# Edge stage of a graph network: one tile in every eight steps is fetched row by row by SyncE

### What does this kernel compute?

```python
x_send, x_recv = x[src], x[dst]
fs = _mlp(x_send, flux_Wh, ...)            # C*2 values a node
fr = _mlp(x_recv, flux_Wh, ...)
flux_send = einsum('ecd,ed->ec', fs.reshape(n_e, c, 2), nvec)
flux_recv = einsum('ecd,ed->ec', fr.reshape(n_e, c, 2), nvec)
a_ws = _mlp((x_send + x_recv) * 0.5, a_Wh, ...)
flux = 0.5 * (flux_send + flux_recv) - 0.5 * a_ws * (x_send - x_recv)
agg = segment_sum(flux, dst, N)
out = layernorm(x + x + agg)
```

### Which lines change?

The tile that SyncE fetches comes once in eight steps in place of once in sixteen, so there are 50 of them in place of 25. Its 128 rows are spread over seven steps, 20, 20, 20, 20, 16, 16, 16 to a step, and signalled on eight semaphores in place of four. The edges' source numbers for all 50 tiles are read once at the start of the stage, multiplied by 1288 on VectorE and written to DRAM (`lone_rows_at`); SyncE reads from there the byte at which each row begins. The register loads of these offsets, and of the bases of `y_parts`, are made in one call for several values and without the runtime check of the bounds; the bases are now loaded eight at a time, in every fourth step, and the remaining ones anew in the first step of the loop. The loops of SyncE and GpSimd go by eight steps a turn instead of sixteen.

```diff
-LONE = 2 * RB
-LONE_AT = (HS - 1) % LONE
-LONE_FIRST = LONE_AT + LONE
-LONE_QUEUES = 4
+LONE_AT = (HS - 1) % RB
+LONE_FIRST = LONE_AT + RB
+LONES = (HS - LONE_FIRST + RB - 1) // RB
+LONE_QUEUES = 8
+LONE_FETCHED = (0, 20, 40, 60, 80, 96, 112, P)
...
+        def several(engine, a, most, why):
+            return nc.values_load_multi_w_load_instructions(a, engines=(engine,), min_val=0, max_val=most, skip_runtime_bounds_check_because=why)[1]
...
+            first = src[LONE_FIRST * HE:(LONE_FIRST + (LONES - 1) * RB) * HE].rearrange("(k t) -> k t", t=RB * HE)[:, 0:P]
+            sp.dma_start(lone_src[0:LONES - 1, :], first).then_inc(lone_src_in, 16)
+            sp.dma_start(lone_src[LONES - 1:LONES, :], src[(HS - 1) * HE:(HS - 1) * HE + P].rearrange("(k t) -> k t", k=1)).then_inc(lone_src_in, 16)
...
+            sp.wait_ge(lone_scaled, 1)
+            sp.dma_start(LONE, lone_bytes[:, :]).then_inc(lone_listed, 16)
...
             def list_lone(h):
-                sp.dma_start(lone_ids[:, :], src[bass.ds((h.c + LONE - 1) * HE, P)].rearrange("(o e) -> o e", o=1)).then_inc(lone_ids_in, 16)
+                n = lone_number(h)
+                if early(h, LONE_AT + 2):
+                    sp.wait_ge(lone_listed, 16)
+                    sp.sem_inc(sems["storing"], 1)
+                sp.dma_start(lone_at[:, :], LONE[bass.ds(n, 1), :]).then_inc(lone_at_in, 16)
...
-                rows_to = lambda k: 8 * k + 4 * (k > 7) + 4 * (k > 14)
-                mine = range(rows_to(turn), rows_to(turn + 1))
-                nodes = nc.values_load_multi_w_load_instructions(lone_ids[0:1, mine.start:mine.stop], engines=(mybir.EngineType.SP,),
-                                                                 min_val=0, max_val=N - 1)[1]
-                for i, node in zip(mine, nodes):
-                    sp.dma_start(lone_rows[i:i + 1, :].rearrange("o (a c) -> o a c", a=2), T5[bass.ds(node, 1), :].rearrange("o (a c) -> o a c", a=2))\
+                mine = range(LONE_FETCHED[turn], LONE_FETCHED[turn + 1])
+                begins = several(mybir.EngineType.SP, lone_at[0:1, mine.start:mine.stop], (N - 1) * 4 * W5, "node numbers of the edges' sources")
+                table = T5.rearrange("n c -> (n c)").bitcast(U8)
+                for i, begin in zip(mine, begins):
+                    sp.dma_start(row_bytes(lone_rows[i:i + 1, :]), table[bass.ds(begin, 4 * W5)].rearrange("(o a c) -> o a c", o=1, a=2))\
                         .then_inc(lone_in[i % LONE_QUEUES], 16)
...
+                    bases[:] = several(mybir.EngineType.SP, base_i[0:1, bass.ds(2 * h.c, RB)], N - 1, "bases are held at or under the last node")
+                at_turn = 2 * (h.place % 4)
+                if h.place == DONE_PEEL + RB and at_turn:
+                    bases[at_turn:] = several(mybir.EngineType.SP, base_i[0:1, bass.ds(2 * h.c, RB - at_turn)], N - 1, "bases are held at or under the last node")
                 for u in range(2):
-                    sp.dma_start(yd[:, h.b % 4, u, C:2 * C], Y3[bass.ds(base_of(sp, 2 * h.c + u) * 3, WK), :]).then_inc(yd_in[h.b % 4], 16)
+                    own_base = bases[at_turn + u]
+                    sp.dma_start(yd[:, h.b % 4, u, C:2 * C], Y3[bass.ds(own_base * 3, WK), :]).then_inc(yd_in[h.b % 4], 16)
...
-            double_turns(sp, step, HS, DONE_PEEL + 2 * RB)
+            chunks(sp, step, HS, RB, DONE_LAG + 1)
...
-                lone = h.place % LONE == LONE_AT and not early(h, LONE_FIRST)
+                lone = h.place % RB == LONE_AT and not early(h, LONE_FIRST)
...
-            double_turns(pool, step, HS, LONE_FIRST + 1)
+            chunks(pool, step, HS, RB)
...
+            dve.wait_ge(lone_src_in, 32)
+            dve.tensor_scalar(lone_bytes[:, :], lone_src[:, :], float(4 * W5), None, ALU.mult).then_inc(lone_scaled, 1)
```

More of the change, by code:

```diff
@@ L111, with __init__ @@
 CLEARS = 101
-LONE = 2 * RB
-LONE_AT = (HS - 1) % LONE
-LONE_FIRST = LONE_AT + LONE
-LONE_QUEUES = 4
-assert E - (HS - 1) * HE >= P and DONE_PEEL + 2 * RB == LONE_FIRST + 2 * LONE + 1
+LONE_AT = (HS - 1) % RB
[3 more added lines that the diff above has]
+LONE_FETCHED = (0, 20, 40, 60, 80, 96, 112, P)
+assert E - (HS - 1) * HE >= P and LONE_FIRST + (LONES - 1) * RB == HS - 1
 Z = T * C // CLEARS
 class Chunk:
-    def __init__(self, r, place, ring=NB, twice=0):
-        self.r, self.place, self.ring, self.twice = r, place, ring, twice
+    def __init__(self, r, place, ring=NB):
+        self.r, self.place, self.ring = r, place, ring
         self.c = r * ring + place
@@ L146, in chunks @@
             body(Chunk(r, peel + j, ring))
[L149 to L156, removed]
 def early(h, n):
@@ L214, in build_program @@
     ACC = scratch("node_sums", (NP, SC))
+    LONE = scratch("lone_rows_at", (LONES, P), I32)
     top = ExitStack()
@@ L259, in build_program @@
                                  fWh, fbh, fWo, fbo, flw, flb, aWh, alw, alb, ET, et, et_in)
-                edge_pass(nc, src, T5, X1, Y3, ET, et, et_in, NEAR16, BASE, BASE_F, ACC, ident, eps_col, aWh, abh, aWo, abo, cnt, alw, alb, out)
+                edge_pass(nc, src, LONE, T5, X1, Y3, ET, et, et_in, NEAR16, BASE, BASE_F, ACC, ident, eps_col, aWh, abh, aWo, abo, cnt, alw, alb, out)
             nc.all_engine_barrier()
@@ L1765, in ring_step, with edge_pass @@
     return Chunk((c - DONE_PEEL) // RB, DONE_PEEL + (c - DONE_PEEL) % RB, RB)
-def edge_pass(nc, src, T5, X1, Y3, ET, et, et_in, NEAR16, BASE, BASE_F, ACC, ident, eps_col, aWh, abh, aWo, abo, cnt, alw, alb, out):
+def edge_pass(nc, src, LONE, T5, X1, Y3, ET, et, et_in, NEAR16, BASE, BASE_F, ACC, ident, eps_col, aWh, abh, aWo, abo, cnt, alw, alb, out):
     LAG = 4
@@ L1777, in edge_pass @@
         rows = sb("rows", [P, RB, TL, W5])
-        lone_rows, lone_ids = sb("lone_rows", [P, W5]), sb("lone_ids", [1, P], I32)
+        lone_rows, lone_at = sb("lone_rows", [P, W5]), sb("lone_at", [1, P], I32)
+        lone_src, lone_bytes = sb("lone_src", [LONES, P], I32), sb("lone_bytes", [LONES, P], I32)
         near = sb("near", [WK, RB, HE], BF16)
@@ L1828, in edge_pass @@
         near_in, yd_in = ring("near_in", 2), ring("yd_in", 4)
-        lone_ids_in, lone_in, lone_placed = sem("lone_ids_in"), ring("lone_in", LONE_QUEUES), sem("lone_placed")
-        lone_number = lambda h: h.twice + (h.place - LONE_AT - 1) // LONE
+        lone_src_in, lone_scaled, lone_listed, lone_at_in, lone_placed = (
+            sem(n) for n in ("lone_src_in", "lone_scaled", "lone_listed", "lone_at_in", "lone_placed"))
+        lone_in = ring("lone_in", LONE_QUEUES)
+        lone_number = lambda h: h.r + (h.place - LONE_AT - 1) // RB
+        row_bytes = lambda a: a.bitcast(U8).rearrange("o (a c) -> o a c", a=2)
         n_loaded = 16 * (2 * (2 + 3 + 1) + 4)
@@ L1864, in _ @@
             sp.dma_start(base_f[:, :], BASE_F[0:SUBS + 2].partition_broadcast(P)).then_inc(L, 16)
+            sp.wait_ge(lone_scaled, 1)
+            sp.dma_start(LONE, lone_bytes[:, :]).then_inc(lone_listed, 16)
             sp.wait_ge(sems["base_in"], 16)
+            bases = []
             def out_of_pair(pair):
@@ L1880, in fetch_lone @@
                 if turn == 0:
-                    sp.wait_ge(lone_ids_in, 16 * (n + 1))
+                    sp.wait_ge(lone_at_in, 16 * (n + 1))
                     sp.sem_inc(sems["storing"], 1)
@@ L1904, in step @@
             def step(h):
-                lone_turn = (h.place - LONE_AT - 1) % LONE
+                turn_of_lone = (h.place - LONE_AT - 1) % RB
                 if not early(h, 4):
@@ L1908, in step @@
                     sp.sem_inc(sems["storing"], 1)
-                if lone_turn == 0 and not early(h, LONE_AT + 1):
+                if turn_of_lone == 0 and not early(h, LONE_AT + 1):
                     list_lone(h)
@@ L1936, in step @@
                 if not early(h, LONE_AT + 1):
-                    if lone_turn < LONE - 1:
-                        fetch_lone(h, lone_turn)
+                    if turn_of_lone < RB - 1:
+                        fetch_lone(h, turn_of_lone)
                     else:
                         place_lone(h)
-            double_turns(sp, step, HS, DONE_PEEL + 2 * RB)
+            chunks(sp, step, HS, RB, DONE_LAG + 1)
             tiles = lambda a: a.rearrange("(j p) c -> p j c", p=P)[:, J0:J, :]
```

### Where does the old version spend its time?

How to read it: one execution, slowest core, us unless ns; L and a number is a source line. 1 busy time by engine, 2 the same in 40 slices (tenths; PEclk the granted TensorE clock), 3 DMA queues, 4 the chain that set the end, 5 groups by cost and what they waited for, 6 DMA issues and landing times.

```text
span 7137.1 us, 176662 instructions
## 1 busy us (share of the span) xinstructions
PE 5406.3 (76%) x49929; PEld 4402.1 (62%) x50131; DVE 4861.2 (68%) x9655; ACT 2628.9 (37%) x5446; POOL 5165.2 (72%) x5041
## 2 busy tenths in 40 slices
PE   2699999999999999946666666666666666666665
PEld 2599999999999999934444444444444444444443
DVE  6899898933223555566777777777777777777776
ACT  0588888920000111123333333333333333333333
POOL 4588887847775777367777777777777777777774
PEclk6799999999999999978888888888888888888887
DMA  5333333446666777656666666666666666666664
GB/s 159 119 139 139 138 138 127 143 169 227 226 227 214 244 238 242 204 153 160 173 166 170 165 170 169 168 168 169 170 165 170 169 171 165 170 166 173 165 170 116
DMA packets 578142, 1230.55 MB, mean 172 GB/s; under 512 B 335288, under 2 KB 416189, under 8 KB 550923
## 3 DMA queue, kind: packets, MB, share of 16 engines
q0 software_dynamic: 211504, 615.59, 32.4%
q1 hardware_dynamic: 316622, 568.88, 24.0%
q10 hardware_dynamic: 49405, 38.76, 1.9%
HBM read 1020.92 MB, written 197.70 MB: 171 GB/s over the span
## 4 chain that ended last, share of the span: by engine, by line
POOL 21%; issue 13%; PE 8%; DMA 6%; SPq 6%; ACT 1%; ACTq 1%; DVE 0%; POOLq 0%; DVEq 0%
POOL edge_rows L1978 21%; DMA edge_rows<-node_table,edge_et 5%; PE edge_mp L2006 4%; SPq L1891 2%; SPq L1888 2%; PE edge_zp L2017 1%; PE edge_tp L1995 1%; SPq L1835 1%; PE edge_tp L1998 1%; ACT edge_h L2082 1%; DMA node_sums<-edge_seg 1%; PE edge_sums_ps L2032 1%; SPq L1923 1%; ACTq L1835 0%; DMA edge_et<-edges_turned 0%
## 5 line engine op out<-in xcount | busy, mean ns | idle before, releaser
L1978 POOL DMA_INDIRECT edge_rows<-node_table,edge_et x3199 | 3041.1, 951 | 975.4 <-issue 923.3
L1995 PE MATMUL edge_tp<-ident,edge_yc 128*128 128x128 f32 x1612 | 539.7, 354 | 1384.2 <-ACT edge_h L2082 1344.5
L1386 PE MATMUL two_acc<-x_parts,win 128*128 128x192 bf16 x16072 | 1387.8, 247 | 17.2 <-issue 11.2
L874 POOL DMA_INDIRECT two_rows<-x_parts,src_at x1120 | 1063.8, 950 | 449.7 <-issue 340.0
L1386 PEld LDWEIGHTS two_acc<-x_parts,win 128*128 128x128 fp8e4 x16072 | 1344.2, 98 | 28.8 <-issue 18.2
L2074 ACT ACTIVATE edge_yc<-edge_rows 128x512 f32<-128x512 f32 x403 | 253.7, 630 | 2571.6 <-DMA edge_rows<-node_table,edge_et 2521.5
L1995 PEld LDWEIGHTS edge_tp<-ident,edge_yc 128*128 128x128 f32 x1612 | 283.9, 176 | 1474.9 <-issue 1407.9
L2006 PE MATMUL edge_mp<-edge_h,edge_W 128*128 128x512 f32 x1612 | 1159.8, 860 | 8.9 <-ACT edge_h L2082 8.9
L1106 ACT ACTIVATE win<-one_count 128x784 fp8e4<-128x784 f32 x1312 | 1071.2, 825 | 144.6 <-PE one_count L1057 80.9
L874 POOL DMA_INDIRECT one_rows<-x_parts,src_at x560 | 862.4, 1540 | 181.7 <-issue 169.4
L2221 DVE TENSOR_REDUCE edge_ssq<-edge_sq 128x8 f32<-128x512 f32 x403 | 276.3, 686 | 959.7 <-ACT edge_sq L2089 953.8
(11 more groups left out here) (334 smaller groups left out, 7475.5 us busy)
## 6 DMA issues: line engine op xcount, KB each, us to landing
win<-adjacency SPq DMA_DIRECT2D x80, 3136.0 KB
adjacency<-win SPq DMA_DIRECT2D x41, 3136.0 KB
edge_near<-near_ids SPq DMA_DIRECT2D x101, 768.0 KB
edge_lone_rows<-node_table SPq DMA_DIRECT2D x3200, 1.3 KB
edge_rows<-node_table,edge_et POOLq DMA_INDIRECT x3199
two_rows<-x_parts,src_at POOLq DMA_INDIRECT x1120
node_table<-two_row SPq DMA_DIRECT2D x49, 322.0 KB
edge_own<-node_table SPq DMA_DIRECT2D x46, 322.0 KB
```

The costliest lines, as they stand in the source:

```text
L874: pool.indirect_dma_start(rows[:, b % ring, e, :], None, XP.rearrange("p (j c) -> (p j) c", c=3 * C), bass.IndirectOffsetOnAxis(ap=src_at[ ...
L1386: mm = pe.matmul(acc[b][:, half * 3 * C:(half + 1) * 3 * C], win[:, b, half, j, :].bitcast(FP8), now[:, j, :], start=(j == 0), stop=(j == ...
L1978: pool.indirect_dma_start(rows[:, h.b, t, :], None, T5, bass.IndirectOffsetOnAxis(ap=et[:, h.b, 0, t:t + 1].bitcast(I32), axis=0))\
L1995: pe.matmul(to, yc[:, h.b % 2, 2 * pr:2 * pr + 2, :].rearrange("p t c -> p (t c)"), ident[:, :], is_transpose=True, start=True, stop=False)
```

### What were the times without the change?

| | |
|---|---|
| time, median of 3 (lowest to highest) | 7139.81 us (7138.31 to 7141.95) |
| profiled execution: time, span | 7138.85 us, 7137.1 us |
| GpSimd busy, share of the span | 5165.2 us, 72% |
| VectorE busy | 4861.2 us, 68% |
| TensorE busy | 5406.3 us, 76% |
| ScalarE busy | 2628.9 us, 37% |
| indirect DMAs of the edge stage (L1978) | 3199, 951 ns each, 975.4 us idle before them |
| one-row DMAs of SyncE (edge_lone_rows) | 3200, 1.3 KB each |
| SyncE's DMA queue, share of 16 DMA engines | 24.0% |
| mean granted TensorE clock | 0.877 |

### Did it help?

New time over old: 0.9955, so close to no change.

The kernel after takes 7107.09 us, median of 5 (7105.73 to 7112.54), beside 7139.81 us before (5 runs, 7138.31 to 7143.77): ratio 0.9955, 95% interval 0.9941 to 0.997, so 32 us less (21 to 42 by the interval).

A forecast was written before the change was run, and what follows sets the result against it. GpSimd's gathers were taken to bound the edge stage: 25 fewer at 1.256 us save 31 us, giving 7108, and a little leak gives 7112 us, range 7104 to 7260, provided SyncE's 78 us fits 79.1 in eight steps.

The forecast's parts named there:

- 25 gathers off at 1.256 us: GpSimd, edge stage: gathers fall from 3199 to 3174, 1.256 us each, 31 us less, giving 7108 us.
- 4 us to leak: Edge stage: a little of the gain may be lost at the start and in single steps, giving 7112 us.
- the point on which the sign hung: SyncE, edge stage: cheaper loads must fit twice the rows into GpSimd's 79.1 us; slower by over 0.2% had chance 0.33.
- the old price of 0.72 us each: SyncE, per row: 0.31 us loading plus 0.41 issuing; 128 rows would take 92 us in eight steps.
- The prediction had 0.41: SyncE, per fetched row with cheaper loads and no multiplication: about 0.41 us, or 52 us in eight steps.
- The rest of SyncE's work: SyncE besides the rows: 26 us in eight steps, from 2.9 a step less about 1.2, plus operands, list and copy.
- the sum of 78 us: SyncE in eight steps: 52 us for rows plus 26 for other work, just fitting GpSimd's 79.1 us.
- the two terms on which its sign hung: SyncE: the row price, 0.06 to 0.1 us a load plus 0.33 to 0.35 an issue, and 26 us other work.
- the 12 for the operands, the list and the copy: SyncE: operands of every fourth and eighth step, list and copy, added within the 26 us for eight steps.
- at 0.44 us a row: SyncE, milder slower case: at this row price the kernel would take 7240 us.
- The prediction's way to slower: SyncE: loads 0.1 to 0.15 us, issues 0.40, needing 90 us in eight steps; about 7650 us. Slower by over 0.2%: 0.33.
- SyncE's overrun is lost in full: Edge stage: GpSimd and TensorE wait for an overrunning SyncE, so the stage grows by 11 us x 50.

### Why was the prediction right?

**GpSimd's gathers set the pace, each at one price.** The prediction took 25 gathers off at 1.256 us, 31 us, and allowed 4 us to leak. The kernel went from 7139.81 to 7107.09 us, 32 us less; from the first gather to the end it is 31.3 us shorter, and nothing leaked. The 25 gathers fewer are the main cause of the gain, and this was shown from several sides. With unchecked register loads and the bases eight at a time, but no gather less, the time stayed (7137.87 us, ratio 0.9999), though SyncE then waited 1250 us in 3800 in place of 76. With no tile fetched by SyncE and its other work as in the kernel after, it was 7176.45 us, by ratio 62 us over the kernel after for 50 gathers. A further gather of only 64 rows took 0.91 us where 128 rows take 0.95.

**Whether SyncE keeps up decides, and it does.** This was the point on which the sign hung. Fetching twice the rows at the old price of 0.72 us each would have needed 92 us for the rows alone in the 79 us of eight steps. A row now costs 0.375 us: 0.32 to issue and 0.055 to load. The prediction had 0.41, that is 52 us where it is 48. The rest of SyncE's work it put at 26 us, and it is 26.6. So the sum of 78 us was 3.4 us too high, and SyncE's slack (its time without work in eight steps) is 4.5 us, not 1. The trace tells this slack by itself: SyncE waits 214.6 us for the sums, 48 times, between 3200 and 7000 us.

**How much of it was luck.** The mechanism was right, but the prediction had no row for the two terms on which its sign hung. It took 0.06 to 0.1 us for a load without its checks, and with 0.33 to 0.35 for an issue that is 0.39 to 0.45 us a row; over 0.415 (the 79.1 us less the 26, in 128 rows) SyncE would have overrun. Both prices came out below these bounds, 0.055 and 0.32. Of the 26 us for the other work only some 14 were worked out from rows (1.7 us a step); the 12 for the operands, the list and the copy were set without one, and that the total is 26.6 is in part luck. One sum does not come out: at 0.44 us a row its own terms give 7270 us and not 7240; nothing hangs on it.

**Each part of the cheaper SyncE work is needed.** The change bundles three savings, and with any one undone the kernel is slower than before:

| put back, alone | measured | cost to SyncE in eight steps |
|---|---|---|
| bounds checks on the row loads | 8516.91 us | 32.5 us |
| multiplication on SyncE | 7451.2 us | 11 us |
| bases loaded one by one and checked | 7331.71 us | 9.0 us as put down before the run, 8.3 by rows |

The results follow from one rule: what the part costs, less 4.5 us of slack, times the 50 tiles. That gives 1400, 325 and 225 us over the kernel after (190 with the 8.3), and 1411, 345 and 225 were measured (by ratio). The eight semaphores in place of four, also part of the change, were not tried by themselves. The prediction's way to slower, an unchecked load of 0.1 to 0.15 us and an issue of 0.40, did not come: most of the load's price lay in its checks, 0.254 us a row, and 0.087 us of the issue's in the multiplication. That SyncE's overrun is lost in full was rightly thought, as the three results show.

**What it missed.** The prediction put the "list and the copy" into the 26 us without seeing what they hold: of the 4 us between the copy of a fetched tile and the next list, 3.6 are SyncE's jump to the head of its loop. The kernel before has the same gap, 3.7 us, once in sixteen steps:

```profile
5138.48 0.54 SPq L1902 DMA_DIRECT2D edge_rows<-edge_lone_rows  x1
5142.73 0.29 SPq L1875 DMA_DIRECT2D edge_lone_ids<-in_src  x1
```

The change doubles the number of jumps. That took 1.8 us in eight steps of the slack, and cost nothing since slack was left: with the jumps halved the kernel stayed at 7109.42 us (ratio 0.996) and SyncE's wait grew from 214.6 to 304.6 us. In the kernel that had no slack, with the bases loaded one by one, halving them brought 96 us (ratio 1.0136 after 1.0271).

### What carries over to other kernels?

Where one engine is bound by the count of its issues, a second sequencer may take issues off it, but its budget has to be made up per row, with the loads, checks, arithmetic and jumps that no busy share shows: here 0.63 us a row (with the bounds checks alone put back) lost 1411 us against the 0.375 that gained 32. Take a sequencer's slack from its rows of waits, not from gaps: a gap that was counted as slack was a jump, and three expectations were off by it. A second helper has to be tested under its own chain: ScalarE, recorded busy for little over a third of its time, could not take 11 rows a step (7392.29 us), in which its own loads and issues and its waits behind its own store both had a part.

### What did the runs show of the hardware?

- A turn of SyncE's loop, with its jump back, cost 3.6 us here (4.21 us with it, 0.61 without, between the same two DMAs). The Trainium skill, Runtime: NRT & Kernel Launch, Instruction fetch mechanics, says that a taken branch whose target is outside the window of two pages stalls for a fetch of the target page. It gives no size; the 3.6 us could be such a stall, but no run here shows the fetch itself.
- A checked register load cost SyncE 0.31 us a value (8 against 12 values in a call) and an unchecked one 0.055 (16 against 20), so the bounds check of a value 0.254 us. The multiplication of a loaded value cost 0.087 us.
- A gather on GpSimd had nearly one price for two sizes (0.91 us for 64 rows, 0.95 for 128, and 0.30 us ahead of each), while a one-row DMA cost SyncE 0.32 us and ScalarE 0.34 (3.79 us for 11). The Trainium skill, DMA: Bandwidth & Descriptors, SWDGE vs HWDGE vs iDMA, calls the path of SyncE and ScalarE the one with the faster setup. Per DMA the rows agree (0.32 us against 0.95, though for one row against 128); per row of the table the gather is by far the cheaper.
- 6400 one-row DMAs beside the gathers left them at 951 ns each in the profiled run, where they took 952 without them.
